# A vision block on one core: the pixels of each channel loaded and sorted in two halves, with a new order of work on every engine

## What was changed

Each load of a channel's half becomes two loads, of 3584 bytes a row each (8 of the 16 pixel rows of a patch), with a semaphore for each. The sort of the first half becomes two sorts of half the size, and each of TensorE's transposes waits only for the one that it reads. The order of the steps of all engines and the PSUM banks are new. Where the diff is cut, the lists go on in the same manner.

```diff
-        x_loaded = [sem(f"x_loaded{i}") for i in range(C)]
+        x_loaded = [[sem(f"x_loaded{i}_{k}") for k in range(PH)] for i in range(C)]
...
-        TOKW_AT = (P45[:, 0, :], P67[:, 0, :], P23[:, 0, :])
+        TOKW_AT = (P01[:, 0, :], P01[:, 1, :], P23[:, 0, :])
...
             def load_x(half, c):
-                if half > 0:
-                    sp.wait_ge(x_sorted[c], half)
                 n = NIMG // HALVES
                 src = x[half * n:(half + 1) * n, c, :, :].rearrange("n (h p) w -> n h (p w)", p=PATCH)
-                sp.dma_start(x_raw[c][0:PAIR, :], src).then_inc(x_loaded[c], 16)
+                for k in range(PH):
+                    if half > 0:
+                        sp.wait_ge(x_sorted[c], k + 1)
+                    s = slice(k * PIX // PH, (k + 1) * PIX // PH)
+                    sp.dma_start(x_raw[c][0:PAIR, s], src[:, :, s]).then_inc(x_loaded[c][k], 16)
 
...
             for c in range(C):
-                for piece, ready, count, dst in ((0, x_sorted[c], 2, x_h), (1, x_split[c], 1, x_l)):
+                for piece, ready, count, dst in ((0, x_sorted[c], PH + 1, x_h), (1, x_split[c], 1, x_l)):
...
-            def sort_pixels(half, c):
-                pool.wait_ge(x_loaded[c], 16 * (half + 1))
-                nc.gpsimd.tensor_copy(patch_pixels(c), row_pixels(c)).then_inc(x_sorted[c], 1)
+            def sort_rows(c, k):
+                pool.wait_ge(x_loaded[c][k], 16)
+                p = slice(k * PATCH // PH, (k + 1) * PATCH // PH)
...
-            sort_pixels(0, 2)
+            sort_rows(2, 0)
+            sort_rows(2, 1)
             vector_copies()
             weight_rests(0)
             weight_rests(1)
             pow_rstd(0)
             pow_rstd(1)
+            bias_res(0)
             weight_rests(2)
-            bias_res(0)
+            bias_res(1)
...
             def pixel_heads(c):
-                act.wait_ge(x_loaded[c], 32)
+                for k in range(PH):
+                    act.wait_ge(x_loaded[c][k], 32)
                 act.wait_ge(xT_in_psum, 2 * PH * (c + 1))
...
             tokw_heads(2)
+            sort_rows(1, 0)
             x_heads(0, 0)
-            sort_pixels(0, 1)
+            sort_rows(1, 1)
             x_heads(0, 1)
             x_heads(0, 2)
             x_heads(0, 3)
+            pixel_heads(0)
             x_heads(0, 4)
-            pixel_heads(0)
             x_heads(0, 5)
             pixel_heads(1)
-            phase_sines()
-            pixel_heads(2)
             scale_weights(0)
             scale_weights(1)
+            pixel_heads(2)
+            weight_heads(0)
+            weight_sums(0)
+            h_bias(0)
+            h_bias(1)
             scale_weights(2)
-            h_bias(0)
-            weight_heads(0)
             weight_heads(1)
+            weight_sums(1)
...
             def pixel_rests(c):
-                dve.wait_ge(x_sorted[c], 2)
+                dve.wait_ge(x_sorted[c], PH + 1)
...
+            sort_rows(0, 0)
             tokw_rests(0)
+            sort_rows(0, 1)
             tokw_rests(1)
-            sort_pixels(0, 0)
+            x_rests(0, 0)
             tokw_rests(2)
-            x_rests(0, 0)
             x_rests(0, 1)
             x_rests(0, 2)
             x_rests(0, 3)
+            reduce_phases()
             x_rests(0, 4)
-            reduce_phases()
             pixel_rests(0)
+            pixel_rests(1)
             vectors()
-            pixel_rests(1)
             x_rests(0, 5)
-            table_copy()
-            pixel_rests(2)
             h_bias(0)
             h_bias(1)
+            pixel_rests(2)
+            thresholds(0)
             output_bias()
             stats_h(0)
             stats_h(1)
-            thresholds(0)
+            thresholds(1)
             h_offsets(0)
             ternary_below(0)
+            ternary(0)
...
-                pe.wait_ge(x_sorted[c], half + 1)
+                pe.wait_ge(x_sorted[c], h + 1)
...
             token_weights(0)
             token_weights(1)
             token_weights(2)
-            keep_warm(P67[:, 1, :], 8)
             x_transposes(0, 0)
-            pe.wait_ge(tokw_done, 3)
             x_transposes(0, 1)
-            keep_warm(P67[:, 1, :], 7)
+            pe.wait_ge(tokw_done, 2)
             x_transposes(0, 2)
+            pe.wait_ge(x_rest, 2)
+            keep_warm(P23[:, 1, :], 3)
             x_transposes(0, 3)
+            embed(1, 0)
             pe.wait_ge(x_rest, 4)
             x_transposes(0, 4)
+            pe.wait_ge(x_rest, 6)
+            x_transposes(0, 5)
+            embed(1, 1)
+            embed(1, 2)
+            pe.wait_ge(x_rest, 8)
             embed(0, 0)
             embed(0, 1)
-            pe.wait_ge(x_rest, 6)
-            x_transposes(0, 5)
+            pe.wait_ge(x_rest, 10)
+            vector_columns()
+            embed(1, 3)
             embed(0, 2)
-            pe.wait_ge(x_rest, 8)
-            vector_columns()
-            pe.wait_ge(x_rest, 10)
-            embed(1, 0)
-            embed(1, 1)
             embed(0, 3)
-            embed(1, 2)
-            embed(1, 3)
+            embed(0, 4)
+            embed(0, 5)
             embed(1, 4)
-            embed(0, 4)
-            pe.wait_ge(x_rest, 12)
-            phase_tables()
-            embed(0, 5)
             embed(1, 5)
             output_bias()
+            weight_means(0)
+            pe.wait_ge(thr_done, 1)
             h_to_T(0)
             h_to_T(1)
-            embed(3, 0)
-            pe.wait_ge(bias_done, 1)
-            weight_means(0)
-            embed(3, 1)
-            pe.wait_ge(thr_done, 1)
             embed(2, 0)
             embed(2, 1)
+            pe.wait_ge(bias_done, 1)
+            weight_means(1)
             embed(2, 2)
+            embed(2, 3)
+            pe.wait_ge(thr_done, 2)
+            embed(3, 0)
+            embed(3, 1)
             embed(3, 2)
             embed(3, 3)
+            embed(2, 4)
+            embed(3, 4)
             pe.wait_ge(res_done, 1)
             x1_to_F(0)
-            embed(2, 3)
+            embed(2, 5)
+            embed(3, 5)
             pe.wait_ge(res_done, 2)
-            weight_means(1)
-            embed(2, 4)
-            embed(2, 5)
-            embed(3, 4)
             ternary_to_F(0, 0)
-            embed(3, 5)
+            ternary_to_F(0, 1)
+            gate_hidden(0, 0)
+            pe.wait_ge(ternT_done, 1)
+            phase_tables()
+            gate_hidden(0, 1)
+            pe.wait_ge(ternT_done, 2)
+            h_to_T(2)
+            pe.wait_ge(gh_done, 2)
             pos_values(0)
-            pe.wait_ge(ternT_done, 1)
-            pe.wait_ge(thr_done, 2)
-            gate_hidden(0, 0)
-            gate_hidden(0, 1)
+            gate_logits(0)
+            blend_hidden(0)
             pe.wait_ge(u_pos_done, 2)
-            blend_hidden(0)
-            gate_logits(0)
             key_phases(0)
-            pe.wait_ge(gate_done, 1)
-            h_to_T(2)
+            pe.wait_ge(bh_done, 1)
             x1_to_F(1)
             pe.wait_ge(th_done, 1)
             kv_values(0)
             pe.wait_ge(x1_rest, 2)
             token_logits(0)
+            pe.wait_ge(res_done, 3)
+            gate_hidden(1, 0)
+            gate_counts(0)
             pe.wait_ge(kvg_done, 1)
             h_to_T(3)
-            gate_counts(0)
             pos_values(1)
-            ternary_to_F(0, 1)
-            pe.wait_ge(ternT_done, 2)
             ternary_to_F(1, 0)
+            gate_hidden(1, 1)
+            pe.wait_ge(ternT_done, 3)
...
```

More of the change, by code:

```diff
@@ L345, in vit_block_program @@
         BIAS_AT = P67
[L346 to L366, removed]
+        THR_AT = (P01[:, 1, :], P67[:, 0, :])
+        TERN_AT = (P45[:, 0, :], P45[:, 1, :], P23[:, 1, :], P23[:, 1, :])
+        X_AT = (P45, P67, P01, P45, P67, P01)
+        EMBED_AT = (P45, P23, P23, P67)
+        HT_AT = (P01, P45, P45, P01)
+        X1_AT = (P01, P23, P45, P67)
+        G1_AT = (P01, P45, P01, P01)
+        KEY_AT = (P01, P45, P45, P45)
+        PV_AT = (P01, P67, P67, P45)
+        KV_AT = (P01, P45, P45, P67)
+        POS_AT = (P23, P45, P45, P01)
+        KVT_AT = (P01, P67, P67, P01)
+        Z_AT = (P67, P01, P67, P01)
+        WO_AT = (P01, P01, P67, P01)
+        X2_AT = (P67, P45, P45, P01)
+        GRAM_AT = (P45, P23, P45, P01)
+        DOWN_AT = (P23, P67, P23, P23)
+        BH_AT = (P23[:, 1, :], P67[:, 1, :], P23[:, 1, :], P23[:, 0, :])
+        GATE_AT = (P23[:, 0, :], P67[:, 0, :], P01[:, 0, :], P23[:, 0, :])
+        LOGIT_AT = (P23[:, 0, :], P23[:, 0, :], P23[:, 1, :], P01[:, 0, :])
+        UP_AT = ((P45, P23, P67, P45), (P45, P01, P23, P45), (P23, P45, P01, P67), (P01, P67, P45, P67))
         block = ctx.enter_context(nc.Block())
@@ L524, in _ @@
             pow_rstd(1)
+            bias_res(0)
             weight_rests(2)
-            bias_res(0)
+            bias_res(1)
             weight_rests(3)
-            bias_res(1)
+            pow_rstd(2)
             pos_products(0, 0)
```

(259 more changed lines are left out.)

52 lines of the change are left out of this document (18 added, 34 removed).

## The program it belongs to

```
patches = patchify(x, 16)                        # 32 x 49 x 768, from 3 channels
h  = patches @ W.T + b                           # D = 256
x1 = layernorm(h)
pos = pos_cos * cumsum(pos_cos * (x1 @ Wpv)) + pos_sin * cumsum(pos_sin * (x1 @ Wpv))
kc, ks = cos/sin(pi * tanh(x1 @ Wk))             # shifted by one token inside the sums
g  = sigmoid(gelu([x1, shift(x1)] @ Wg1) @ Wg2)
kv = (kc * cumsum(kc_s * kv_values * g) + ks * cumsum(ks_s * kv_values * g)) / sqrt(cumsum(g))
bw = softmax(gelu(x1 @ Wb1) @ Wb2)
h  = h + x1 + layernorm(bw0 * pos + bw1 * kv) @ Wo + bo
t(w) = sign(w) * (|w| > 0.5 * mean|w|)           # ternary weights
h  = h + t(w_down)(rms_norm(gelu(t(w_up)(rms_norm(layernorm(h))))))
```

## The kernel as it stood

| | before |
|---|---|
| median of 3 runs | 206.39 us (206.05 to 207.77) |
| profiled execution, its own time | 207.13 us |
| its span | 205.4 us |
| mean granted clock of TensorE | 0.991 |
| TensorE matmuls busy | 191.1 us (93%) |
| VectorE busy | 165.3 us (80%) |
| ScalarE busy | 136.1 us (66%) |
| GpSimd busy | 112.9 us (55%) |
| first half's pixels, loads of 784 KB | 7.5 us from issue to landing (median of all six) |

### Its profile

One profiled execution on the slowest core, in us unless ns is written; L12 is line 12 of the kernel. 1 busy time (PEld: TensorE's weight loads), 2 busy tenths in 40 slices (PEclk: granted clock), 3 DMA queues, 4 the chain that ended last, 5 costly groups with the idle time before them and its releaser, 6 DMA issues.

```text
span 205.4 us, 3841 instructions
## 1 busy us (share of the span) xinstructions
PE 191.1 (93%) x1411; PEld 141.8 (69%) x1411; DVE 165.3 (80%) x397; ACT 136.1 (66%) x216; POOL 112.9 (55%) x79
## 2 busy tenths in 40 slices
PE   7897998799999989999999999899999999999990
PEld 2565566456556765666577558499888996997990
DVE  4367948887797899869999799999998999636533
ACT  0586999851659987993769799845966346915600
POOL 4002448659009896999969975857597331201010
PEclk9999999699999999999999999999999999999999
DMA  6999999970000000000000000000020002001102
GB/s 213 282 268 271 311 387 226 218 144 3 0 3 0 0 0 3 0 0 5 0 0 2 3 2 0 0 3 2 3 78 0 3 9 72 0 0 51 31 2 78
DMA packets 15835, 13.72 MB, mean 67 GB/s; under 512 B 10133, under 2 KB 14633, under 8 KB 15817
## 3 DMA queue, kind: packets, MB, share of 16 engines
q1 hardware_dynamic: 15520, 13.42, 24.6%
q10 hardware_dynamic: 296, 0.06, 0.2%
HBM read 9.47 MB, written 1.61 MB: 54 GB/s over the span
## 4 chain that ended last, share of the span: by engine, by line
PE 69%; DMA 9%; ACT 8%; DVE 5%; SPq 3%; issue 3%; POOL 1%; DVEq 0%; ACTq 0%
PE pair L1461 16%; PE pair L1590 14%; PE pair L1404 10%; PE pair L1569 8%; DMA arena<-in_x_dram 6%; PE pair L1580 5%; PE pair L1553 4%; PE pair L1415 4%; PE pair L1421 3%; DMA x_l<-arena 3%; SPq L401 3%; PE pair L1503 2%; DVE arena L1099 2%; DVE arena L1061 1%; ACT ring_T L631 1%
## 5 line engine op out<-in xcount | busy, mean ns | idle before, releaser
L1099 DVE TENSOR_TENSOR_SCAN arena<-inside,arena 128x784 f32<-128x784 f32 x16 | 33.1, 2083 | 0.0
L1461 PE MATMUL pair<-x_h,aw_h 128*128 128x392 f16 x88 | 29.3, 333 | 0.7 <-ACT x_l L721 0.7
L1590 PE MATMUL pair<-dnT,arena 128*98 128x256 f16 x256 | 29.8, 273 | 0.0
L1461 PE MATMUL pair<-x_h,aw_l 128*128 128x392 f16 x88 | 29.3, 332 | 0.0
L1461 PE MATMUL pair<-x_l,aw_h 128*128 128x392 f16 x88 | 29.2, 332 | 0.0
L1590 PEld LDWEIGHTS pair<-dnT,arena 128*98 128x98 f16 x256 | 28.0, 124 | 0.6
L1404 PE MATMUL pair<-x_h,tokw_hl 128*128 128x392 f16 x96 | 26.4, 343 | 2.0 <-DMA x_l<-arena 2.0
L487 POOL TENSOR_TENSOR arena<-arena,table 128x784 f32<-128x784 f32 x8 | 18.9, 2367 | 15.6 <-DVE arena L1099 15.6
L1569 PE MATMUL pair<-x_h,upT 128*128 128x392 f16 x64 | 21.1, 329 | 0.7 <-DVE kvg L1088 0.6
L1569 PE MATMUL pair<-x_l,upT 128*128 128x392 f16 x64 | 21.1, 329 | 0.0
L769 ACT ACTIVATE pair<-pair 128x784 f32<-128x784 f32 x16 | 13.0, 815 | 11.0 <-PE pair L1569 11.0
(11 more groups left out here) (194 smaller groups left out, 476.7 us busy)
## 6 DMA issues: line engine op xcount, KB each, us to landing
arena<-in_x_dram SPq DMA_DIRECT2D x6, 784.0 KB, 7.5
out_dram<-aw_f SPq DMA_DIRECT2D x8, 196.0 KB
up_f<-in_L_ffn_w_up_dram SPq DMA_DIRECT2D x1, 1024.0 KB, 10.1
dn_f<-in_L_ffn_w_down_dram SPq DMA_DIRECT2D x1, 1024.0 KB, 12.1
tokw_f<-in_L_tok_W_dram SPq DMA_DIRECT2D x1, 768.0 KB, 4.4
aw_f<-in_L_attn_Wg_dram SPq DMA_DIRECT2D x1, 512.0 KB, 7.8
aw_f<-in_L_attn_Wpv_dram SPq DMA_DIRECT2D x1, 256.0 KB, 7.2
aw_f<-in_L_attn_Wk_dram SPq DMA_DIRECT2D x1, 256.0 KB, 8.0
```

The lines of the kernel that those rows point to most:

```text
L1099: nc.vector.tensor_tensor_scan(m, inside[:, :], u, 0.0, ALU.mult, ALU.add).then_inc(done, 1)
L1461: ins = mm(images(o), w[:, at:at + 128], v, start=(n == 0), stop=(n == total - 1))
L1590: ins = mm(tiles(DOWN_AT[g])[:, t, :], ghl[:, f, a, t * TT:(t + 1) * TT], dnT[:, f, :], start=(f == 0 and a == 0 and t % 2 == 0), stop=(f ...
```

## A guess before measuring

It took pixel arrival, then the DMA engines, as the bound: 206.4 - 3 (earlier embedding) + 3 (longer TensorE wait) - 1 (earlier group 0 and closed idle time) = 205.4 us, range 202.5 to 208.5.

## Measured

Slower: a run takes 2.0% more time than it did.

The kernel after takes 210.4 us, the median of 4 runs (209.78 to 212.05), against 206.22 us before (205.91 to 207.77): a ratio of 1.020, with a 95% interval of 1.0117 to 1.0283. It is slower, and outside the range that was given (202.5 to 208.5). Ratios here leave out executions that took over 1.5% longer than the fastest of their kernel; medians and ranges keep them.

A forecast was written before the change was run, and what follows sets the result against it.

The forecast's parts named there:

- That DMAs bound the first 37 us, so that an earlier start of the embedding comes back as a wait: Second-half transposes: same bytes, DMA engines already full, so the 3 us won return as a longer TensorE wait.
- An embedding that starts 3 us earlier: First-half embedding: half of the 1.69 us sort hidden, embed(1, 0) placed earlier, 12 fillers gone; start about 3 us earlier.
- The transposed pixels still at 37 us: Second half of the images: transposing DMAs hold SyncE's queue until 37.3 us and should still end near 37 us.
- The order has little to close: I estimate 1 us in all.: Earlier start of group 0 and idle time closed by the new order, VectorE and TensorE nearly full: 1 us gained.
- the sum: Whole kernel: 206.4 - 3 (earlier embedding) + 3 (longer wait) - 1 (earlier group 0 and order) = 205.4 us.
- The way to the slower side: Full DMA stage slowed some 2 us, TensorE at lower clock after its wait: 209 us; chance of slower by over 1% 0.26.
- Smaller pieces that slow the DMA stage: Pixel loads: twice as many, half as long pieces slow a full DMA stage by some 2 us; part of the 209 us case.

## Looking back

### Why the prediction was wrong

The main cause, stated first: the new order of the work, not the half loads, made the kernel slower, and with two places in it mended the loss was gone. With the half loads and half sorts alone, in the old order, the kernel took 206.84 us beside 206.75 us for the kernel before. With the new order and whole loads it took 210.12 us.

- **First place.** The new order put two steps of the embedding of group 3, whose pixels were there, behind the wait for the second channel's transposed pixels, and TensorE stood idle 1.47 us at 42.9 us. With only these two steps moved ahead of the wait, the kernel took 208.51 us instead of 210.40 us. The direction is likely and the size open: of four runs, one took 210.43 us, at the lowest mean clock of the four, and in two traces with the same clock from 30 to 40 us (0.83) the move is worth 0.57 us. The rest of the 1.9 us may be the clock.
- **Second place.** The step that TensorE waits for at `attention_out(1)` stood on VectorE behind a scan, and the new order had a product of GpSimd run beside this scan. The scan took 4.04 instead of 1.79 us, and TensorE waited 2.4 us. With the two steps moved and this one taken ahead of the scan, the kernel was level with the one before (ratio 0.9976, 0.994 to 1.0012). With the scan left where it was and the GpSimd product moved instead, it was level too (0.9983, 0.9943 to 1.0022). Both intervals lie below that of the embedding's move alone (1.0106, 1.0035 to 1.0177), though that kernel ran on another chip. In the traces the first of the two edits is worth 1.25 us.

The two traces' values, 0.57 and 1.25 us, make up less than the loss of 3.4 to 4.2 us. The clock has a part in the rest that these runs do not size: on one chip the fastest run of the kernel before (205.18 us), of the half loads in the old order (204.09) and of the embedding's move (208.1) was each time the one with a mean clock of 1.000, while the kernel after and the new order with whole loads ran at 0.961 to 0.978. A higher clock did not help while both places stood: with fillers put back it was 0.984 to 0.987, and the time 210.36 us.

Point by point:

- **That DMAs bound the first 37 us, so that an earlier start of the embedding comes back as a wait.** Right in kind, where it was tried alone. In the old order with half loads TensorE's wait for the transposed pixels grew from 2.0 to 2.8 us and the time stayed.
- **An embedding that starts 3 us earlier.** It started at 16.58 instead of 17.64 us, 1.1 us earlier, and ended its first half at 31.3 instead of 30.9 us. The third channel landed late in that execution, the matmuls waited for sorts and splits, and the granted clock of the first 18 us was 0.83. With 15 filler matmuls put back that clock was 1.00 and the time 210.36 us, so the low clock of this stretch did not reach the end.
- **The transposed pixels still at 37 us.** Misread: 37.3 us was the landing of the first channel's pixels alone. In the kernel before the sixth transposing DMA was issued at 41.02 us, and it was for the second channel that the kernel after waited until 42.93 us. The start of the transposes hardly moved: the queue got to the first at 25.3 to 27.1 us in the eight profiled executions, with whole loads (26.05, 26.75) and half loads (25.26, 25.42, 25.52, 26.52, 26.93, 27.07) alike.
- **"The order has little to close: I estimate 1 us in all."** This is the step that failed, and by its sign: the sum had the new order at -1 us, and with whole loads and the new order the kernel took 3.4 us more than the kernel before on the same chip (210.12 against 206.75 us). From 100 to 130 us VectorE was busy 28.70 and TensorE 28.91 of 30 us. That was read as a bound on what a new order can gain. It is also a warning of what one can lose, since any reshuffle of two nearly full engines may put a wait of one behind the other. TensorE fell to 27.45 us in that stretch. The sum had no term for such a loss, and the range ended at 208.5 us. A busy share also hides work that stands still: VectorE's scans, 1.79 us undisturbed, took 2.65 and 2.50 us for two of them in this very stretch of the kernel before, beside GpSimd's products.
- **The way to the slower side.** Its time, 209 us, was near the 210.4 us measured, but by luck, since neither of its causes was the one. Smaller pieces that slow the DMA stage were refuted by the half loads in the old order. And TensorE did not come out of its wait for pixels at the lower clock: in the kernel after the granted clock was 1.00 from 40 to 60 us, around the wait that ended at 42.93 us. It was the kernel before that ran at the lower level (0.50 from 38 to 40 us) right after its wait.

The Trainium skill, in its page "SBUF — State Buffer", section "Who interferes with whom", says that a VectorE instruction with two SBUF inputs contends with a GpSimd instruction that reads SBUF, and that the one that loses is blocked, not slowed in proportion. The traces agree for this scan beside large products: it reads two SBUF tensors, and took 1.79 us with only a small power (98x4) beside it, 2.37 us with 0.71 us of a GpSimd sum beside it, and 4.04 us with 2.39 us of GpSimd's work beside it. The increase (0.58 and 2.25 us) is nearly the whole overlap. The small power, which had begun 0.28 us ahead of the scan and ended 0.72 us into it, did not hold it up.

### What to carry to other kernels

When a change comes with a new order of work, price the two apart, and for engines that are each above 95% busy take the new order as a risk as large as its hoped gain. Look at each step that TensorE waits for, and at what stands ahead of it on its engine: work that nobody waits for soon should stand behind it, and steps whose data are there should stand ahead of a wait for data that are not. A scan of VectorE beside large products of GpSimd is to be counted at its own time plus the time for which they overlap it.

### What the runs showed of the hardware

- A scan of 128x784 in float32 on VectorE took between 1.75 and 4.04 us in these traces as single executions, and in the long ones that are looked at here GpSimd worked beside it. It also works the other way: a power of 98x4 on GpSimd, 1.0 us undisturbed, took 2.44 us where it began just after a scan (126.14 us and 125.97 us, in the kernel after).
- Two operations of GpSimd in a row kept the scan out from 120.82 to 123.21 us: it did not get its turn between the first, which ended at 121.53 us, and the second. This is read from the durations; no run aimed at it.
- Loads of 3584 bytes a row, twice as many, were no slower than loads of 7168 bytes. The last of the first half landed at 14.65, 14.94, 14.98 and 16.40 us with halves, and at 14.08 and 15.07 us with whole rows. The same loads thus land up to 1.75 us apart from one execution to the next.
